# A fused graph network kernel: new order of work at the opening and at the end, x loaded behind the first gate's weights

## What was changed

At the opening: x is loaded behind the first gate's weights, ahead of the other two and of the biases. The largest values of the second and third gate are found after the norm, and the scales that need them later still. Four tiles of the first norm (8 to 11) run on GpSimd instead of two. The first two groups of products are cut into halves of 256 columns, in the order group 0, group 1 over the first half, then both over the second; the transposes of the own weights and of more adjacency tiles lie between their products, and 48 small products on ones stand ahead of them. At the end: the hidden layers of chunks 0 and 1 both follow the first gate sum of the last chunk, their output layers the second, and their statistics and norm move inside that chunk; banks and waits of the last part are put in a new order. Some builds of combined tiles are moved behind the first two gate chunks. The diff, cut to its core:

```diff
-TURN_ADJ_AT = {(0, 8): 4, (0, 22): 5, (1, 2): 6, (1, 12): 7, (1, 24): 8, (2, 2): 9, (2, 14): 10, (2, 26): 11,
-               (3, 6): 12, (3, 18): 13, (3, 28): 14, (4, 0): 15}
-TURN_X_AT = {(1, 18): 0, (1, 30): 1, (2, 8): 2, (2, 20): 3, (3, 0): 4, (3, 12): 5, (3, 24): 6, (4, 6): 7}
-SPREAD_AT = {(8, 16): (0, 1), (9, 0): (2, 3), (9, 16): (4, 5), (10, 0): (6, 7)}
-DEG_TOP_AT = (7, 20)
+
+TURN_ADJ_AT = {(0, 16): 2, (1, 20): 3, (0, 36): 4, (0, 50): 5, (1, 34): 6, (1, 46): 7, (2, 8): 8, (2, 18): 9,
+               (2, 30): 10, (3, 10): 11, (3, 24): 12, (4, 4): 13, (4, 14): 14, (4, 24): 15}
+TURN_X_AT = {(2, 12): 2, (2, 24): 3, (3, 2): 4, (3, 14): 5, (3, 28): 6, (4, 8): 7}
+SPREAD_AT = {(8, 24): (0, 1), (9, 8): (2, 3), (9, 24): (4, 5), (10, 8): (6, 7)}
+DEG_TOP_AT = (8, 8)

...
-X_BANKS = [2, 3]
-TH_BANKS = [(0, 1), (2, 3), (6, 7), (0, 1)]
+X_BANKS = [4, 5, 2, 3, 2, 3, 2, 3]
+
+WARM_ON = 48
+TH_BANKS = [(0, 1), (2, 3), (6, 7), (4, 5)]
 OUT_BANKS = [0, 1, 2, 3, 6, 7, 4, 5]
...
                 sp.dma_start(wst[q], src.rearrange("(m p) k -> p m k", p=P)).then_inc(gate_w_loaded[q], 16)
+                if q == 0:
+                    for c in range(CHUNKS):
+                        for b in range(2):
+                            sp.dma_start(xs[:, 4 * c + 2 * b:4 * c + 2 * b + 2, :],
+                                         rows_of(x, c)[:, b]).then_inc(x_loaded[c], 16)
             for i, src in enumerate((r_b, z_b, h_b, o1_b)):
                 sp.dma_start(bias_rows[FT * i:FT * i + FT, :], src.rearrange("(m p) -> m p", p=P)).then_inc(biases_loaded, 16)
-            for c in range(CHUNKS):
...
             pool.wait_ge(ident16_ready, 1)
-            first_norm(8)
-            first_norm(9)
+            for j in range(8, 12):
...
                 if final:
-                    split_final(1)
                     hidden_on(0)
+                    hidden_on(1)
+                    split_final(2)
...
-                if final:
-                    hidden_on(1)
-                elif K == HEADS_AT:
+                if K == HEADS_AT:
                     split_final(0)
...
                 switch_on(K, 2)
+                if K == HEADS_AT:
+                    split_final(1)
...
                 if final:
-                    split_final(2)
+                    normalise(0)
                 else:
                     split_state(K + 1)
...
                 switch_on(K, 4)
+                if final:
+                    normalise(1)
                 switch_on(K, 5)
...
             take_turned(0)
+            park_combined(0)
             take_turned(1)
-            park_combined(0)
             take_turned(2)
+            cast(0)
+            first_norm(4, 8)
             take_biases()
             park_combined(1)
-            cast(0)
             cast(1)
-            first_norm(4, 8)
-            first_norm(10, 12)
             first_left(0)
             first_left(2)
             cast(2)
+            first_left(1)
+            first_left(3)
             cast(3)
             park_combined(2)
-            first_left(1)
-            first_left(3)
             cast(4)
+            cast(5)
+            cast(6)
+            cast(7)
             own_weights(0)
...
             dve.wait_ge(in_w_loaded, 16 * 2)
             nc.vector.tensor_reduce(wmax[:, 3:4], inw.rearrange("p s k n -> p (s k n)"), AX.X, ALU.max,
                                     apply_absolute_value=True).then_inc(w_maxed, 1)
-            for q in range(3):
-                gate_max(q)
-            stats_of(0)
-            stats_of(1)
-            stats_of(2)
-
-            dve.wait_ge(ident16_ready, 1)
-            dve.wait_ge(w_max_turned, 1)
-            link(nc.vector.tensor_reduce(wtop[0:4, 0:1], bank[0][0:4, 0:P], AX.X, ALU.max))
-            nc.vector.tensor_scalar(wtop[0:4, 1:5], ident[0:4, 0:4], wtop[0:4, 0:1], None,
-                                    ALU.mult).then_inc(w_top_ready, 1)
-            stats_of(3)
+            gate_max(0)
+            for c in range(CHUNKS):
+                stats_of(c)
             inverse_root(slice(0, TILES))
             nc.vector.tensor_scalar(rstd0[:, :], rstd[:, :], STATE_SCALE, None, ALU.mult)
             nc.vector.scalar_tensor_tensor(shift0[:, :], mv[:, :, 0], -STATE_SCALE, rstd[:, :],
@@ -1039,54 +1036,62 @@
             dve.wait_ge(norms_ready, 1)
             normalise0(0)
             normalise0(3)
+            take_adj(0)
+            gate_max(1)
+            gate_max(2)
+            take_adj(1)
+            first_low(0)
+            first_low(2)
+
+            dve.wait_ge(ident_ready, 1)
+            dve.wait_ge(w_max_turned, 1)
+            link(nc.vector.tensor_reduce(wtop[0:4, 0:1], bank[7][0:4, 0:P], AX.X, ALU.max))
+            nc.vector.tensor_scalar(wtop[0:4, 1:5], ident[0:4, 0:4], wtop[0:4, 0:1], None,
+                                    ALU.mult).then_inc(w_top_ready, 1)
+            first_state(0)
+            first_state(1)
             dve.wait_ge(w_top_spread, 1)
-            link(nc.vector.tensor_scalar(wbound[:, 3:4], bank[0][:, 3:4], float(D), 1.0, ALU.mult, ALU.max))
-            link(nc.vector.tensor_scalar(wbound[:, 0:3], bank[0][:, 0:3], wbound[:, 3:4], 2.0 ** -100,
+            link(nc.vector.tensor_scalar(wbound[:, 3:4], bank[7][:, 3:4], float(D), 1.0, ALU.mult, ALU.max))
+            link(nc.vector.tensor_scalar(wbound[:, 0:3], bank[7][:, 0:3], wbound[:, 3:4], 2.0 ** -100,
                                          ALU.mult, ALU.max))
             link(nc.vector.tensor_scalar(sigma[:, :].bitcast(I32), wbound[:, 0:3].bitcast(I32), EXP_MASK, None,
                                          ALU.bitwise_and))
             nc.vector.tensor_scalar(sigma[:, :].bitcast(I32), sigma[:, :].bitcast(I32), -1.0, (14 + 254) * MANT,
                                     ALU.mult, ALU.add).then_inc(sigma_ready, 1)
-            take_adj(0)
-            first_low(0)
-            take_adj(1)
-            first_low(2)
+            first_low(1)
+            first_low(3)
             take_adj(2)
             take_adj(3)
-            first_low(1)
-            first_low(3)
             dve.wait_ge(sigma_ready, 1)
             dve.wait_ge(b_all_loaded, 16 * 2)
             dve.wait_ge(wc_parked, 3)
...
+            take_adj(6)
+            take_adj(7)
             low_own(0)
-            take_adj(5)
             low_own(1)
-            take_adj(6)
             low_own(2)
-            take_adj(7)
             bias_term(1)
-            first_state(0)
             take_adj(8)
+            first_state(2)
             bias_term(2)
-            first_state(1)
             take_adj(9)
...
                 if K == HEADS_AT:
                     split_final(0)
+                elif final:
+                    first_layer(0)
+                    first_layer(1)
                 add_degrees(K, 2)
...
                 keep_part(K, 0)
+                if K == HEADS_AT:
+                    split_final(1)
+                elif final:
+                    norms(0)
...
                 if final:
-                    split_final(2)
                     add_degrees(K, 4)
-                    first_layer_taken(0)
...
             split_uv0(5)
             split_state(0, 0)
             split_state(0, 1)
-            build(5)
+            build(4)
             split_uv0(6)
-            build(5)
+            build(2)
             split_uv0(7)
...
             for i in range(12, 16):
-                build(3)
+                build(4)
                 split_uv0(i)
...
-            first_layer_stats(0)
+            split_column(0)
             split_final(CHUNKS - 1)
-            first_layer(1)
-            norms(0)
-            split_column(0)
             first_layer(2)
+            split_h2(0)
             first_layer(3)
-            split_h2(0)
             norms(1)
             split_column(1)
             split_h2(1)
-            split_h2(2)
...
                 if b == 0:
+                    split_h2(2)
+                elif b == 1:
                     split_h2(3)
...
             def turn_own_w(q):
-                pe.wait_ge(wc_parked, 2 if q == 0 else 3)
+                pe.wait_ge(wc_parked, 3)
+                if q == 0:
+
+                    pe.wait_ge(state_first, 1)
...
-                if i >= 2:
+
+                if i < 2:
+                    pe.wait_ge(wc_parked, 2)
+                elif i < 4:
+                    pe.wait_ge(own_w_split, 3)
+                else:
                     pe.wait_ge(state_first, i - 1)
-                else:
-                    pe.wait_ge(own_w_split, 3)
                 for j in range(4):
-                    last = nc.tensor.transpose(bank[X_BANKS[i % 2]][:, j * P:(j + 1) * P],
+                    last = nc.tensor.transpose(bank[X_BANKS[i]][:, j * P:(j + 1) * P],
                                                xs[:, 4 * c + j, f * P:(f + 1) * P], ident[:, :])
...
-            def group0(g, first, final):
+            def group0(g, i, half=None):

                 p, d, q, f = GROUPS0[g]
```

(186 more changed lines are left out.)

20 lines of the change are left out of this document (4 added, 16 removed).

## The program it belongs to

```python
h = jnp.maximum(_layernorm(x), 0.0)
# first layer, Af = adj as float
state = h
for _ in range(5):
    s_in = state @ in_W.T + in_b
    s_out = state @ out_W.T + out_b
    a = jnp.concatenate([Af @ s_in, Af.T @ s_out, state], axis=-1)
    r = jax.nn.sigmoid(a @ r_W.T + r_b)
    z = jax.nn.sigmoid(a @ z_W.T + z_b)
    joined = jnp.concatenate([Af @ s_in, Af.T @ s_out, r * state], axis=-1)
    state = (1.0 - z) * state + z * jnp.tanh(joined @ h_W.T + h_b)
x = x + jnp.tanh(state @ o1_W.T + o1_b) @ o2_W.T + o2_b
# second layer
h = jnp.maximum(_layernorm(x), 0.0)
s = adj_f @ h[:, 0]                      # zero where a row has no neighbour
x = x + jax.nn.relu(h @ w_self.T + s[:, None] * jnp.sum(w_neigh, axis=1)[None, :])
```

## Baseline

| | value |
|---|---|
| time, median of 3 runs | 1087.49 us (1086.95 to 1087.97) |
| the profiled execution: its own time, its span | 1088.6 us, 1086.6 us |
| TensorE (PE) busy | 1066.1 us, 98% of the span |
| VectorE (DVE) busy | 661.1 us, 61% |
| ScalarE (ACT) busy | 381.6 us, 35% |
| GpSimd (POOL) busy | 114.6 us, 11% |
| share of TensorE in the chain that ended last | 91% |

### Its profile

One profiled execution on the slowest core, in us unless ns is written; L12 is line 12 of the kernel. 1 busy time (PEld: TensorE's weight loads), 2 busy tenths in 40 slices (PEclk: granted clock), 3 DMA queues, 4 the chain that ended last, 5 costly groups with the idle time before them and its releaser, 6 DMA issues.

```text
span 1086.6 us, 13208 instructions
## 1 busy us (share of the span) xinstructions
PE 1066.1 (98%) x5431; PEld 526.0 (48%) x5431; DVE 661.1 (61%) x1003; ACT 381.6 (35%) x576; POOL 114.6 (11%) x107
## 2 busy tenths in 40 slices
PE   8799999999999999999999999999999999999997
PEld 6454444444444444444444454444444444444466
DVE  6898977687477228724732863373277337416687
ACT  4957323134232223322322333222233223223344
POOL 0319090000030000000000000000000000400000
PEclk9899999999999999999999999999999999999999
DMA  9930000000000000000000000000000021000002
GB/s 337 356 122 1 1 1 1 1 1 1 1 1 1 1 1 1 1 1 1 1 1 1 1 1 1 1 1 1 1 1 1 1 81 41 1 1 1 1 1 79
DMA packets 9675, 28.24 MB, mean 26 GB/s; under 512 B 776, under 2 KB 4752, under 8 KB 7568
## 3 DMA queue, kind: packets, MB, share of 16 engines
q1 hardware_dynamic: 9616, 27.40, 7.0%
HBM read 25.30 MB, written 2.10 MB: 25 GB/s over the span
## 4 chain that ended last, share of the span: by engine, by line
PE 91%; DVE 4%; ACT 2%; SPq 1%; DMA 1%; issue 1%; DVEq 0%; ACTq 0%
PE psum L1726 40%; PE psum L1708 36%; PE psum L1619 10%; PE psum L1811 1%; DMA work<-adj_dram 1%; SPq L380 1%; PE psum L1864 1%; PE psum L1605 1%; DVE psum L1195 0%; PE psum L1851 0%; ACT Xv L500 0%; DVE psum L1194 0%; DVE stats L1308 0%; PE psum L2012 0%; DVE Xv L1527 0%
## 5 line engine op out<-in xcount | busy, mean ns | idle before, releaser
L1726 PE MATMUL psum<-work,W 128*128 128x512 f16 x2160 | 469.4, 379 | 0.0
L1726 PEld LDWEIGHTS psum<-work,W 128*128 128x128 f16 x2160 | 211.4, 98 | 253.2
L1708 PE MATMUL psum<-Xv,Lp 128*128 128x512 fp8e4 x896 | 197.0, 379 | 0.0
L1708 PE MATMUL psum<-Xu,Lp 128*128 128x512 fp8e4 x896 | 196.6, 379 | 0.0
L1708 PEld LDWEIGHTS psum<-Xu,Lp 128*128 128x128 f16 x896 | 87.7, 98 | 104.8
L1708 PEld LDWEIGHTS psum<-Xv,Lp 128*128 128x128 f16 x896 | 87.7, 98 | 103.5
L641 ACT ACTIVATE psum<-psum,biases,inv 128x512 f32<-128x512 f32 x80 | 60.0, 750 | 211.2 <-DVE psum L1195 211.2
L1178 DVE SCALAR_TENSOR_TENSOR work<-work,u_scale 128x512 f16<-128x512 f32 x48 | 36.4, 758 | 130.4 <-ACT work L618 130.4
L1194 DVE SCALAR_TENSOR_TENSOR psum<-work,c_gate,psum 128x512 f32<-128x512 f16 x120 | 89.8, 749 | 26.9 <-PE psum L1726 25.7
L465 POOL TENSOR_TENSOR work<-work 128x512 f32<-128x512 f32 x16 | 20.8, 1300 | 703.7 <-ACT work L587 703.7
L1195 DVE SCALAR_TENSOR_TENSOR psum<-work,c_gate,psum 128x512 f32<-128x512 f16 x120 | 90.7, 756 | 4.2
(11 more groups left out here) (180 smaller groups left out, 900.5 us busy)
## 6 DMA issues: line engine op xcount, KB each, us to landing
work<-adj_dram SPq DMA_DIRECT2D x16, 1024.0 KB, 7.2
Xv<-x_dram SPq DMA_DIRECT2D x8, 256.0 KB, 7.8
Xv<-x_dram SPq DMA_DIRECT2D x4, 512.0 KB, 8.4
out_dram<-Xv SPq DMA_DIRECT2D x8, 256.0 KB, 2.0
Xu<-L_gnn_r_W_dram SPq DMA_DIRECT2D x1, 768.0 KB, 6.9
Xu<-L_gnn_z_W_dram SPq DMA_DIRECT2D x1, 768.0 KB, 8.8
Xu<-L_gnn_h_W_dram SPq DMA_DIRECT2D x1, 768.0 KB, 10.3
Xu<-L_gnn_o_W_dram SPq DMA_DIRECT2D x2, 256.0 KB, 3.2
```

The source lines that it names most:

```text
L1708: last = mm(bank[SET_BANKS[d][b]], Lp[:, part, piece, i, :], moving(d, p, right, i), start=(fresh and i == 0 and part == HI), stop=(i == H ...
L1726: last = mm(b, W16[:, wp, q, k, m * P:(m + 1) * P], src, start=(first and i == 0 and j == 0), stop=(final and i == len(kts) - 1 and j == 2))
```

## Forecast, written ahead of the run

It took the opening as bound by data and the other engines, and TensorE as never resting from 37.31 us on; 1087.5 less 3.5 (opening) and 2.5 (end) gave about 1081.5 us, range 1077.5 to 1086.

## On the chip

Slower: a run takes 0.59% more time than it did.

The changed kernel takes 1094.51 us (median of 4 runs, 1093.73 to 1096.06) against 1087.73 us for the kernel before in the same session (4 runs, 1086.95 to 1088.03). The ratio is 1.0059, 95% interval 1.0043 to 1.0075: slower by 6.8 us at the medians. The execution that was profiled is the longest of the four (1096.06 us, span 1094.0, mean granted clock 0.988); the other three have spans of 1091.6 to 1092.4 us at 0.993, so some 2 us of its span are probably that one execution's own lower clock.

A forecast was written before the change was run, and what follows sets the result against it.

The forecast's parts named there:

- it only fills its waits: End: one output layer moved ahead of the last gate products costs TensorE no work, fills waits (1.14 us in one place); 2.5 us.
- a better clock in the last 72 products: End: the last 72 products, 9.67 us, may run nearer the 8.3 us that the pace of the earlier 24 gives.
- The opening: 3.5 us gained: Opening: first product 4.5 us earlier, clock kept up worth 1.6, less added transposes, half-width products and a wait; net 3 to 4.
- The price of the half-width products: Opening: 64 products become 128 of half width, costing 0.2 to 1.0 us.
- the waits inside the first two groups of products: Opening: VectorE's chain ahead of the third left half may hold the second group of products 1 us.
- The strongest way to the other side: Opening stalls at new waits, end keeps its VectorE chain, half-width products cost 1 us more: 1089 us; slower given 0.04.

## Looking back

### Why the prediction was wrong

It forecast 1081.5 us, a gain of 6 us; the kernel took 1094.5, a loss of 6.8. The main cause of the outcome lies in the end, where TensorE now rests 4.23 us because its covering work was moved away and VectorE's queue was filled, runs at a lower clock behind that and behind the neighbour sums, and where VectorE's closing loop grew from 13.05 to 15.6 us. The new end by itself, with the old opening, made the kernel 5.4 us slower (ratio 1.0051); the new opening by itself made it 1.7 us slower (1.0016).

**The end: "it only fills its waits", 2.5 us gained.** This step failed. The forecast saw that the output layer of chunk 1 (half of 7.07 us) moves ahead of the last gate products and that TensorE's total work stays. It did fill one wait, of 1.05 us, ahead of those products. But the forecast did not ask what that layer had covered at its old place, nor what the VectorE steps that move with it would delay. After the last gate sum, VectorE must add the degree terms, and ScalarE must take the tanh of the gate and then that of the hidden layer, before the output layer of chunk 2 can start. Before, TensorE spent that time on chunk 1's output layer. Now it rests 4.23 us. The larger part of this rest is VectorE's queue: the change puts 6.4 us of sums and statistics and 2.6 us of the half norm (the norm of chunks 0 and 1) into it inside the last chunk, ahead of the gate steps, so that its last degree term ends 4.6 us after the gate sum (1047.8 against 1043.2 us), where it ended 1.6 us after it before. Those 3.0 us more leave about 1.2 us for the lost cover alone. Two runs agree. With nine short steps of the norm left out, the wait fell from 4.23 to 2.38 us. With the statistics of chunk 1 and the half norm moved behind the chunk (and with them ScalarE's normalising and TensorE's turn of chunk 0), it fell to 1.20 us; yet the time stayed at 1095.0, as by its rows the same work then held up the turns of the second layer by 0.49 and 3.65 us. So the length of the wait is shown by runs; its price in time is not, since the first of these gained 2.3 us by the medians with overlapping intervals, the second gained nothing, and no run put the output layer alone back to its old place.

**The closing order.** The forecast gave no price to it. The second neighbour sum now goes ahead of the turn of chunk 2, and VectorE splits chunks 2 and 3 inside its closing loop, which sets the end, where it split only chunk 3 there: from the column sum to its last step VectorE took 13.05 us before and 15.6 with the new end. Put alone into the kernel before, this order cost 1.5 us (ratio 1.0012). Taken out of the new end, the ratio fell from 1.0051 to 1.0036, with overlapping intervals. So of the end's 5.4 us about 1.5 are the closing order, and the other 4 stand ahead of the column sum.

**The clock of the end.** The forecast hoped for a better clock in the last 72 products. They did take 8.02 us, near the 8.3 it named, but that is no gain, as the low clock came earlier and more often. With the new end alone the output layer behind the wait took 5.42 us, against 3.73 for the same products at full clock, the first own term 4.45 against 2.78, and the last two turns 3.47 against 2.22: 4.6 us more, of which the last products return 1.65. Not all of it goes with the wait. With the shorter norm the output layer ran at full clock and the own term still took 4.45 us. With 64 small products in the wait both ran at full clock, but the clock then fell from 1070 us on (0.66 granted from 1070 to 1080 us), and the total was 0.65 us lower, with overlapping intervals.

The profiled executions of the kernel before and of the new end alone (spans 1086.6 and 1092.1 us) can be set side by side. At the last gate sum, with the output layer of chunk 1 counted in both, the new end is 1.4 us ahead. From there to TensorE's last product it loses 5.5 us: its wait of 4.20 stands against two of 0.87 and 1.14 before, 2.2 more, and about 3 are the clock. Behind TensorE's last product it loses another 1.4. That is the account of one pair of executions. How the 4 us ahead of the column sum divide between waits and clock in general stays open: the clock moves when one wait is filled, and the runs of one kernel differ by 1 to 4.5 us along with their mean clock.

**The opening: 3.5 us gained.** The start was nearly right: the first product was forecast near 33 us, 4.5 earlier, and stands at 33.75, 3.56 earlier, and the granted clock from 30 to 40 us rose from 0.51 to 1.00. The price of the half-width products was right too: with the waits gone, 26 of them span 2.85 us, 110 ns each, against 216 ns for a wide one (14 in 3.03 us in the kernel before), so 64 pairs cost about 0.2 us. What was mis-sized is the waits inside the first two groups of products, which are now cut into halves. They were put at 1 us and are 3.0: 1.54 us for two state tiles that VectorE makes only behind the search for the largest weight, and 1.49 us for the third low half, behind the weight scales. The forecast had read VectorE's new order, but priced only the second. Also, all three own-weight transposes moved between the groups (1.47 us), not one. With VectorE's order changed so that both waits go, the new opening took 1086.1 us, 3.75 less than with them and 2.2 us less than before (ratio 0.9981). So the opening was worth 2.2 of its 3.5 us, and the two waits, with the clock behind them, lost it. In the profiled executions of two of the five kernels with these waits the 20 products behind the second took 4.01 us, in the other three 2.34.

**The strongest way to the other side** was named rightly in kind (stalls at new waits, VectorE's chain at the end), but priced at 1089, as if the end could only stay as it was. It became 5.4 us worse.

The Trainium skill, page "TensorE: Matmul & The Clock Gate", section "Part 1: The HAM clock gate", says that the array runs at 1.2 GHz when it has been idle and at 2.4 GHz when busy, and that the moment of change varies from run to run. The rows agree as far as they go: 5.42 and 4.45 us are between the full-clock times and twice those, the granted clock in stretches of 2 us was as low as 0.50, and the same 20 products behind the same waits took 2.34 us in three executions and 4.01 in two. But rests do not account for all of it: with the new end alone the granted clock was 0.50 from 1068 to 1070 us, while by its rows TensorE had been busy since 1048.8 (9.99 of the 10 us from 1050 on, all 10 of the next).

### What to carry to other kernels

Before work of the busiest engine is moved to an earlier place, look at what it covers where it stands: the part of the other engines' chain that nothing else covers becomes a wait (here 1.2 us for the lost cover, 4.2 with the delay in VectorE's queue). Work put into the queue of an engine that is "only 60% busy" delays every step behind it in that queue; read that engine's rows in that stretch, not its share of the span. When a group is broken up so as to start earlier, list each wait inside it with the time at which its giver gets there: here 3 us of new waits undid most of a start 3.6 us earlier, and a change of VectorE's order took them away, for 3.75 us of time.

### What the runs showed of the hardware

- A rest of 1.63 to 1.66 us that began 2.8 us after the end of one of 1.54 was followed by 20 products in 4.01 us (new opening alone, shorter norm) or in 2.34 us (small products in the wait, late statistics), and one of 1.49 us by 2.34 (the kernel after). So rests of this size may or may not go with a lower clock, in otherwise equal openings.
- Filling a rest of 4.2 us with small products kept the granted clock at 1.00 from 1040 to 1070 us, where it had been 0.76 to 0.93 in the kernel after, but in the next 10 us it fell to 0.66. The low clock moved rather than went.
- The clock also fell with no rest in front. With the new end alone, TensorE ran the 128 two-column products of the first neighbour sum in 3.35 us, at a granted clock of 1.00 from 1064 to 1066 us, and the clock behind them was 0.66 (1066 to 1068 us) and 0.50 (1068 to 1070 us). The kernel before kept full clock behind its first such block (own term 2.78 us) and had 0.50 behind the second (1072 to 1074 us). What decides between the two is not shown.
- Executions of one kernel, the changed one with the shorter norm, spread over 4.5 us (1090.5 to 1095.02), along with mean clocks of 0.995 to 0.989.
